# First stage of a four-stage kernel: last turns moved to other banks, front rows normalised on ScalarE one batch earlier, GpSimd's key spreading and the loads reordered

**Profile.** The page is one execution under the profiler, slowest core; times in us unless marked ns, Lnnn a source line. Parts: engine busy times, 40 slices in busy tenths (PEclk is TensorE's granted clock), DMA queues, the critical chain, the costliest instruction groups (busy, mean ns, idle before and its releaser), DMA issues. The chain is left out here.

```text
span 2176.3 us, 41600 instructions
## 1 busy us (share of the span) xinstructions
PE 2027.9 (93%) x14630; PEld 1686.5 (77%) x14630; DVE 1591.1 (73%) x4691; ACT 832.9 (38%) x1579; POOL 516.7 (24%) x500
## 2 busy tenths in 40 slices
PE   5766899999999999999999999699999999999997
PEld 4445799999999999999999999466676766666675
DVE  5764788988898889888888886566665656656563
ACT  4433321232113321332123211465656556565653
POOL 3422332133313331233223320120201112021100
PEclk9886899999999999999999999799999999999998
DMA  5550000000000000000000000211021010102100
GB/s 152 186 189 29 2 16 15 0 15 15 15 7 8 15 15 8 8 15 15 10 5 15 15 10 4 86 38 49 30 58 39 28 48 19 48 29 58 39 20 10
DMA packets 60437, 75.39 MB, mean 35 GB/s; under 512 B 5024, under 2 KB 47264, under 8 KB 60320
## 3 DMA queue, kind: packets, MB, share of 16 engines
q1 hardware_dynamic: 58144, 70.01, 10.7%
q10 hardware_dynamic: 2176, 4.19, 0.5%
HBM read 40.64 MB, written 16.78 MB: 26 GB/s over the span
## 5 line engine op out<-in xcount | busy, mean ns | idle before, releaser
L755 PE MATMUL b_bank<-key_up,key_rows 128*128 128x256 f32 x2048 | 451.1, 380 | 0.4 <-DVE key_rows L979 0.4
L755 PEld LDWEIGHTS b_bank<-key_up,key_rows 128*128 128x128 f32 x2048 | 388.1, 190 | 53.9 <-DVE key_rows L979 0.7
L56 PE MATMUL b_bank<-b_x_hi,b_key_lo 128*128 128x256 f32 x1024 | 293.0, 286 | 9.4 <-ACT key_rows L823 9.2
L1708 DVE TENSOR_REDUCE c_nmax<-c_score 128x1 f32<-128x576 f32 x256 | 191.7, 752 | 145.9 <-PE c_score L1360 145.6
L57 PE MATMUL b_bank<-b_x_lo,b_key_hi 128*128 128x256 f32 x1024 | 286.9, 280 | 0.0
L58 PE MATMUL b_bank<-b_x_hi,b_key_hi 128*128 128x256 f32 x1024 | 286.5, 280 | 0.0
L1586 ACT ACTIVATE c_probs<-c_score,c_nmax 128x576 f32<-128x576 f32 x256 | 190.0, 742 | 191.3 <-DVE c_nmax L1708 188.1
L746 PE MATMUL b_bank<-b_weigh_v,b_hot_u 128*128 128x64 f16 x4096 | 234.3, 247 | 0.2 <-DVE key_rows L979 0.2
L746 PEld LDWEIGHTS b_bank<-b_weigh_v,b_hot_u 128*128 128x128 f16 x4096 | 230.1, 125 | 3.3 <-issue 0.3
L818 ACT ACTIVATE b_expo<-b_delta 128x64 f32<-128x64 f32 x32 | 8.2, 257 | 583.4 <-DVE b_coords L907 583.4
L1378 PEld LDWEIGHTS c_turn<-ident,c_probs 128*128 128x128 f32 (+1 forms) x1280 | 140.9, 134 | 103.0 <-issue 72.8
(11 more groups left out here) (234 smaller groups left out, 3499.4 us busy)
## 6 DMA issues: line engine op xcount, KB each, us to landing
c_q_parts<-c_q_parts SPq DMA_DIRECT2D x64, 256.0 KB, 3.7
a_xa<-in_x_dram SPq DMA_DIRECT2D x8, 512.0 KB, 3.6
a_xr<-in_x_dram SPq DMA_DIRECT2D x8, 512.0 KB, 5.0
key_rows<-in_L_ffn_key_in_dram SPq DMA_DIRECT2D x8, 512.0 KB, 4.5
key_up<-in_L_ffn_key_out_dram SPq DMA_DIRECT2D x8, 512.0 KB, 5.6
x_rows<-a_x SPq DMA_DIRECT2D x8, 512.0 KB, 3.8
x_norm_t<-a_xt ACTq DMA_DIRECT2D x8, 512.0 KB, 2.8
b_x_raw<-x_norm_t SPq DMA_DIRECT2D x16, 256.0 KB, 2.7
```

What stands on the lines that cost most here:

```text
L56: pe.matmul(out, w_lo, x_hi, start=start, stop=False)
L755: last = pe.matmul(up_b[t][:, 0:D], gated[:, v, t * P:(t + 1) * P], key_up[:, v, :], start=(v == 0), stop=(v == NV - 1))
L1708: dve.tensor_reduce(out=nmax[:, k:k + 1], in_=score_v[k % 2], op=ALU.max, axis=AXXY, negate=True).then_inc(max_done.sem, 1)
```

**Starting point.**

| | before |
|---|---|
| median of 3 runs | 2176.08 us |
| profiled execution, its own time | 2178.04 us |
| its span in the trace | 2176.3 us |
| TensorE busy | 2027.9 us, 93% |
| VectorE busy | 1591.1 us, 73% |
| ScalarE busy | 832.9 us, 38% |
| GpSimd busy | 516.7 us, 24% |
| mean granted TensorE clock | 0.972 of full speed |
| first stage | 0 to about 172 us |

**Task.**

```python
def _L0_xattn_ref(v, k, q):            # 16 heads of 16; context 8 x 64 x 256
    scores = jnp.einsum('bhqd,bhkd->bhqk', split(q), split(k))
    av = jnp.einsum('bhqk,bhkd->bhqd', jax.nn.silu(scores), split(v))
    return av.transpose(0, 2, 1, 3).reshape(b, av.shape[2], -1)

x = x + _L0_xattn_ref(ctx, ctx, _layernorm(x, axis=-1))
x = x + _L0_ffn_ref(_layernorm(x, axis=-1), ...)   # first takes mean and variance over all 4096 rows
...
```

**Patch.** The last turns write `back_b` in place of `trans`, and TensorE's values of the next batch wait there for the batch statistics (`bn_taken`). `xa` has two buffers. VectorE takes the front moments of b + 3 (not b + 2) and a negated, scaled mean; ScalarE makes the front rows from it. GpSimd starts the key spreading of a step when the rows of b - 1 have been normalised. The context rows are loaded from ScalarE's queue, and the first turns wait for them alone. The store of the turned rows moves to SyncE's queue, and the further table loads are spread over steps 1 to 3.

```diff
-        xa, xr = sb("a_xa", [P, T, D]), sb("a_xr", [P, T, D])
+        xa, xr = two("a_xa", [P, T, D]), sb("a_xr", [P, T, D])
+        neg_mean = sb("a_neg_mean", [P, T])
 # SyncE
-            load_a(0)
-            sp.dma_start(ctx_rows[:, :, :], ...).then_inc(ctx_in.sem, 16)
-            [ctx_twice in two halves, on ctx_in]
-            load_a(1) ... load_r(0); load_a(2)
+            load_a(0)
+            load_a(1)
+            [ctx_twice in two halves, on pairs_in]
+            load_r(0) ... load_a(2); load_a(3)
+            for b in range(B):
                 [slices b of key_rows and key_up]
+                if 1 <= b <= len(cst["key_loads"]):
+                    sp.dma_start(*cst["key_loads"][b - 1]).then_inc(tables_in.sem, 16)
+                if b + 4 < B:
+                    load_a(b + 4)
+                if b > 0:
+                    store_turned(b - 1)
                 [store x1 of b; load_r(b + 1)]
 # GpSimd
             def step(b, p, front, ahead, far, back):
                 if ahead:
+                    if back:
+                        wait_apart(pool, rows1_done.sem, rows1_done.at(b, 0), passed.sem)
                     spread_keys(pool, b + 2, p, 0)
-                    rsqrt(var_x, rs_x, b + 2, 0, chain)
+                if far:
+                    rsqrt(var_x, rs_x, b + 3, 0, chain)
+                if ahead:
                     for c in range(1, C):
                         spread_keys(pool, b + 2, p, c)
+                    spread_values(b + 2, p)
                 rsqrt(var_1, rs_1, b, 1, chain)
-                if ahead:
-                    spread_values(b + 2, p)
 # TensorE
-            pe.wait_ge(ctx_in.sem, 48)
+            pe.wait_ge(ctx_in.sem, 16)
             def front_turn(b):
-                    pe.wait_ge(bn_taken.sem, bn_taken.at(b, c + 1 - 3 * C))
+                    pe.wait_ge(q_lo_done.sem, q_lo_done.at(b, c + 1 - C))
             def values_back(b):
-                    pe.wait_ge(x1_done.sem, x1_done.at(b, j + 1 - 2))
+                    pe.wait_ge(bn_taken.sem, bn_taken.at(b, j + 1 - C))
             def back(b):
-                    pe.wait_ge(bn_taken.sem, bn_taken.at(b, c + 1 - C))
-                        last = pe.transpose(trans[c][...], rows1[...], ident[:, :])
+                        last = pe.transpose(back_b[c][...], rows1[...], ident[:, :])
 # ScalarE
+            act.dma_start(ctx_rows[:, :, :], ...).then_inc(ctx_in.sem, 16)
+            def front_rows(b, p):
+                act.wait_ge(mean_x.sem, mean_x.at(b, 1))
+                if not isinstance(b, int) or b > 0:
+                    act.wait_ge(front_tr.sem, front_tr.at(b, 0))
+                for t in range(T):
+                    last = act.activation(rows[:, t, :], xa[p][:, t, :], ACT.Identity,
+                                          bias=neg_mean[:, t:t + 1], scale=rstd[0][:, t:t + 1])
+                last.then_inc(rows_done.sem, 1)
             def step(b, p, has_front, ahead, far, has_back):
                 [silus of b + 1; back of b - 1; attn of b]
                 if ahead:
                     queries_high(b + 2)
+                if far:
+                    front_rows(b + 3, 1 - p)
 # VectorE
             def step(b, p, has_front, ahead, far, has_back):
-                if ahead:
-                    front_moments(b + 2, chain)
-                    front_rows(b + 2)
+                if far:
+                    front_moments(b + 3, 1 - p, chain)
                 if has_back:
                     back(b - 1)
+                if far:
+                    front_means(b + 3)
                 if ahead:
                     queries_low(b + 2)
                 [x1 of b, its moments, its normalised rows]
```

More of the change, by code:

```diff
@@ L113, in attend_context @@
         gamma_beta = sb("a_gamma_beta", [P, 2, C])
-        ctx_in, gb_in, tables_in = sig("a_ctx_in"), sig("a_gb_in"), sig("a_tables_in")
-        xa_in, xr_in = sig("a_xa_in", 16), sig("a_xr_in", 16)
+        ctx_in, pairs_in, gb_in, tables_in = sig("a_ctx_in"), sig("a_pairs_in"), sig("a_gb_in"), sig("a_tables_in")
+        xa_in, xr_in = [sig(f"a_xa_in{p}", 8) for p in range(2)], sig("a_xr_in", 16)
         consts, ctx_tr, ctx_ev, passed = sig("a_consts"), sig("a_ctx_tr"), sig("a_ctx_ev"), sig("a_passed")
         ctx_lo_done = sig("a_ctx_lo_done")
-        var_x, rs_x, rows_done = sig("a_var_x", 1), sig("a_rs_x", 1), sig("a_rows_done", 1, 1)
-        front_tr, q_hi_done, q_lo_done = sig("a_front_tr", 2), sig("a_q_hi_done", 2), sig("a_q_lo_done", 2)
+        var_x, rs_x, mean_x, rows_done = sig("a_var_x", 1), sig("a_rs_x", 1), sig("a_mean_x", 1), sig("a_rows_done", 1, 1)
+        front_tr, q_hi_done, q_lo_done = sig("a_front_tr", 2), sig("a_q_hi_done", 2), sig("a_q_lo_done", 2, 2)
         keys_ready, vals_ready = sig("a_keys_ready", 2 * C), sig("a_vals_ready", 1)
@@ L127, in attend_context @@
         var_1, rs_1, rows1_done = sig("a_var_1", 1), sig("a_rs_1", 1), sig("a_rows1_done", 1)
-        last_tr, xt_done, bn_taken = sig("a_last_tr", 2), sig("a_xt_done", 2), sig("a_bn_taken", C, 3 * C)
+        last_tr, xt_done, bn_taken = sig("a_last_tr", 2), sig("a_xt_done", 2), sig("a_bn_taken", C, C)
         x1_kept, xt_kept = sig("a_x1_kept", 16, 16), sig("a_xt_kept", 16, 16)
@@ L135, in steps @@
         def steps(eng, step):
-            step(0, 0, True, True, False)
+            step(0, 0, True, True, True, False)
             with eng.Fori(0, (B - 4) // 2) as i:
[L141 to L148, removed]
+                step(2 * i + 1, 1, True, True, True, True)
+                step(2 * i + 2, 0, True, True, True, True)
+            step(B - 3, 1, True, True, False, True)
+            step(B - 2, 0, True, False, False, True)
+            step(B - 1, 1, False, False, False, True)
         def spread_keys(eng, b, p, c):
@@ L159, in links_before @@
         def links_before(b):
-            return 2 + (2 * b if not isinstance(b, int) or b <= B - 2 else B - 2 + b)
+            return 3 + 2 * b if not isinstance(b, int) or b <= B - 3 else B + b
         @block.sync
@@ L165, in load_a, with load_r, store_turned @@
             def load_a(b):
-                sp.wait_ge(rows_done.sem, rows_done.at(b, 0))
-                sp.dma_start(xa[:, :, :], at_batch(x, b)).then_inc(xa_in.sem, 16)
+                if b >= 2:
+                    sp.wait_ge(rows_done.sem, rows_done.at(b - 1, 0))
+                sp.dma_start(xa[b % 2][:, :, :], x[b, :, :].rearrange("(t p) d -> p t d", p=P)).then_inc(xa_in[b % 2].sem, 16)
+            def load_r(b):
+                if b >= 1:
+                    sp.wait_ge(x1_done.sem, x1_done.at(b, 0))
+                sp.dma_start(xr[:, :, :], x[b, :, :].rearrange("(t p) d -> p t d", p=P)).then_inc(xr_in.sem, 16)
+            def store_turned(b):
+                sp.wait_ge(xt_done.sem, xt_done.at(b, C))
+                sp.dma_start(xt_dram[:, :, b * N:(b + 1) * N].rearrange("c p n -> p c n"), xt[:, :, :]).then_inc(xt_kept.sem, 16)
             load_a(0)
-            sp.dma_start(ctx_rows[:, :, :], ctx.rearrange("b s d -> (b s) d")
-                         .rearrange("(t p) d -> p t d", p=P)).then_inc(ctx_in.sem, 16)
+            load_a(1)
             for half in range(2):
                 sp.dma_start(ctx_twice[64 * half:64 * half + 64, :, :],
-                             ctx.rearrange("b s d -> s b d")).then_inc(ctx_in.sem, 16)
-            load_a(1)
+                             ctx.rearrange("b s d -> s b d")).then_inc(pairs_in.sem, 16)
+            load_r(0)
             for k, name in enumerate(("gamma", "beta")):
@@ L179, in _ @@
                              allow_slow_non_contiguous=True).then_inc(gb_in.sem, 16)
[L181 to L186, removed]
             load_a(2)
-            def step(b, p, front, ahead, back):
-                if not isinstance(b, int) or b == 0:
-                    load_a(b + 3)
+            load_a(3)
+            for b in range(B):
                 for dst, src in ((cst["key_rows"], cst["key_in"]), (cst["key_up"], cst["key_out"])):
[L195 to L199, removed]
+                    sp.dma_start(dst[:, b * SLICE:(b + 1) * SLICE, :],
+                                 src.rearrange("(u v) d -> u v d", u=P)[:, b * SLICE:(b + 1) * SLICE, :]).then_inc(tables_in.sem, 16)
+                if 1 <= b <= len(cst["key_loads"]):
[4 more added lines that the diff above has]
+                    store_turned(b - 1)
                 sp.wait_ge(x1_done.sem, x1_done.at(b, 2))
-                sp.dma_start(at_batch(x1_dram, b), x1[:, :, :]).then_inc(x1_kept.sem, 16)
-                if front:
+                sp.dma_start(x1_dram[b, :, :].rearrange("(t p) d -> p t d", p=P), x1[:, :, :]).then_inc(x1_kept.sem, 16)
+                if b + 1 < B:
                     load_r(b + 1)
-            steps(sp, step)
+            store_turned(B - 1)
             sp.wait_ge(tables_in.sem, 16 * (2 * B + len(cst["key_loads"])))
             sp.wait_ge(x1_kept.sem, x1_kept.at(B, 0))
```

(89 more changed lines are left out.)

**Outcome.** New time over old: 0.9851, so faster.

The changed kernel took 2143.61 us, the median of 4 runs (2141.97 to 2143.89), against 2176.03 us of the kernel before (4 runs, 2174.02 to 2178.33): a ratio of 0.9851 with a 95% interval of 0.9838 to 0.9863, 32.4 us less.

A forecast was written before the change was run, and what follows sets the result against it. VectorE's order bounds the first stage's batches, afterwards ScalarE with the loop through x1. Five batches save 27 us and the start 5, 32 us less: 2144 us, range 2136 to 2156 us.

The forecast's parts named there:

- The sum: First stage: five full batches save 27 us and the start 5 us, 32 us less, giving 2144 us.
- the 27 forecast: First stage, five full batches: each goes from 17.99 to 12.6 us, saving 5 x 5.4 = 27 us.
- VectorE's order sets the pace of a batch: First stage before the change: VectorE's order of work sets the 17.99 us batch; TensorE stands 3.84 us before the front turn.
- the front's root, its rows and the clash with GpSimd's key spreading leave the chain: VectorE's chain in a batch: root's wait 1.58, front rows 2.82 and 1.8 us of slowed second normalisation go, leaving 11.8 us.
- ScalarE becomes the new limit, with the loop through x1: First stage after the change: ScalarE, with some 11.2 us of work per batch, and the x1 loop, root and last turn limit.
- banks of their own free the front turn from the statistics: First stage, TensorE: the front turn, which stood 3.84 us until VectorE took the batch statistics, no longer waits for them.
- the look one batch ahead takes the front out of the chain: First stage, VectorE's chain: counted as the root's wait, 1.58 us, and the front rows, 2.82 us, taken out.
- ScalarE's four activations take about 2.2 us: ScalarE, each batch: four activations are gained; two of that size took 1.08 us, so about 2.2 us.
- The start was predicted at 5 us: Kernel start: saves about 5 us, as TensorE's first turns stood until 13.81 us for the paired context they don't read.
- the last two batches keep their time: End of the first stage: the last two batches have no front, so nothing is saved there.
- Crowded loads and a late root, the way to 2180 us: First stage: late loads and front rows waiting for GpSimd's root keep batches at 18 us, start gain lost; slower 0.02.

**Why the prediction was right, and where it wasn't.**

The kernel went from 2176.03 to 2143.61 us; the prediction was 2144 us, within 2136 to 2156, and faster. The main cause is that the front of a batch left VectorE's order in the first stage: the five batches that have a front went from 17.96 to 12.08 us each, 29.4 us in all, and the start lost a wait of some 6 us. The sum held as a whole and not in every step, and that the total came so close is partly luck: the batches gave 2.4 us more than the 27 forecast, the start at least 1 us more than 5, the last two batches 1.1 us that were not counted, while 2.8 us were lost behind the first stage, which was taken as unchanged.

- That VectorE's order sets the pace of a batch was right before the change, and stayed right behind it, but narrowly. In a batch of the changed kernel VectorE waits only for the two roots, and with the front rows put back on VectorE, still a batch ahead, a batch took 14.1 us, though ScalarE had less to do. But the last of the five batches, in which no further front is prepared and VectorE works 2.5 us less, took only 0.4 us less, 11.68 against 12.07.
- That the front's root, its rows and the clash with GpSimd's key spreading leave the chain, 1.58, 2.82 and 1.8 us of a batch: the clash was sized well, 3.25 to 1.38 us in the trace, and taking the spreading's new wait away cost 11.7 us over the five batches. The other two left only in part. The front's root and the negated mean made of it are still in VectorE's order, with 0.76 us of waiting and 1.00 us of work, so that these two terms brought about 0.9 and 1.8 us. About 0.8 us that the sum didn't have came from the high queries, for which VectorE waits 0.3 and no longer 1.1 us. TensorE's clock has part in this: the front turn that these queries are copied from took 1.97 us in a batch before and 1.09 after, with a mean granted clock of 0.87 and 1.00 over the five batches.
- The Trainium skill, GPSIMD Engine Reference, Key points, says that GpSimd shares its SBUF interfaces with VectorE and contends with VectorE's instructions in a two-port mode or with two SBUF inputs. The trace agrees for the mean on 128x4, which has two SBUF inputs: 0.15 us alone and 1.00 us beside the key spreading; the moments took 1.40 us either way. The normalisation is slowed too, 1.38 us alone and 2.23 to 4.28 us beside the spreading; no run shows which mode it ran in.
- That ScalarE becomes the new limit, with the loop through x1, is the step that failed, as far as ScalarE goes. It was indeed busy for most of a batch, 10.2 of 12.2 us. But with half of its front rows left out the five batches took 60.45 us against 60.42, and its Silus waited longer instead. A high share of busy time was taken for a limit; what still ends last is VectorE's chain from one normalisation of x1 to the next. The loop through x1 and the last turn comes close behind it: it is what the 11.68 us of the last of the five batches follow, where VectorE waits 1.44 and 1.52 us for what hangs on the last and the front turn. TensorE was busy for a larger share still, 10.6 of 12.2 us, and waited 1.27 us for VectorE's low queries.
- That banks of their own free the front turn from the statistics, which held it for 3.84 us, was true of the order before and worth nothing after: with the last turns back in the shared banks the kernel took 2143.86 us and the five batches 60.43. The statistics came late only because the front's moments, root and rows stood ahead of them in VectorE's order.
- That the look one batch ahead takes the front out of the chain was in the sum, as the root's wait and the rows. It is the largest single part: with ScalarE making the rows in the step that turns them, a batch took 16.4 us and the kernel 2167.90 us. The parts don't add up: look-ahead, held-back spreading and rows on ScalarE, each undone alone, cost 21.5, 11.7 and 10.1 us, more than 29.4 together. In all three the granted clock fell below 1.00 again, to 0.85, 0.93 and 0.90 in the mean over the batches, so a part of each may be TensorE's; how large a part was not tried.
- That ScalarE's four activations take about 2.2 us was right, 2.08 us. No change of function tables came with them: the trace has two table loads in the first stage, at 1.35 and 14.35 us, as before the change at 0.80 and 19.80, and none in the batches. The Trainium skill, ScalarE: Activation LUTs, Table sets, says that cheap functions such as identity and copy lie in every set; the trace agrees.
- The start was predicted at 5 us. With the wait for the paired context put back alone, the first x1 was stored at 47.55 us, where three variants with the same start and without it stored it at 41.07 to 41.53: 6.0 to 6.5 us. In the changed kernel's own profile it was 8.4 us.
- That the last two batches keep their time held within 1.1 us (35.87 to 34.73 us from the sixth x1 to the second stage).
- Crowded loads and a late root, the way to 2180 us, did not come: from 63.5 to 75.7 us the transfers ran at 350 GB/s, and from 36 to 134 us no engine waited for a load. The moved store and the spread table loads were not undone alone; before the change, too, no engine waited for a load from 45 to 173 us, so nothing shows a gain by them in the batches.

Not settled is what lies behind the first stage. From the second stage's first load to the end the kernel before took 2003.2 us in its profile and the changed one 2006.0. The six variants took 2002.8 to 2008.6, with the same code there, so that the 2.8 us are no more than their spread. In all seven VectorE's group that writes `b_hot_u` has a mean of 2396 or 2397 ns, where it was 2308 before. Why it differs was not tried.

**What to carry to other kernels.**

When one engine's order sets the pace, ask of each of its instructions what the next must wait for, and move a whole sub-chain (moments, root, rows) a step ahead before moving work to another engine: the same activations on ScalarE brought 21.5 us more when made a batch earlier. A wait named by the profile (TensorE for the statistics) can be a symptom of what stands ahead of the releaser, so that a bank of its own brings nothing. An engine that is busy for 84% of a stretch isn't its limit until taking work from it shortens the stretch, and how much it shortens it tells how near the next limit is: 2.5 us less work for VectorE in one batch brought 0.4.

**What the runs showed of the hardware.**

A 128x4 operation of VectorE took 0.15 us with GpSimd idle and 1.00 us beside one key spreading of 1.04 us: it ended with the spreading, so its cost was the other engine's and not its own.

TensorE's granted clock was 0.87 in the mean from 47 to 137 us before, and 1.00 from 40 to 98 us after. Before the change it stood 3.84 us ahead of a front turn in a batch; afterwards it was idle for 1.3 us at most in the batch shown.

```profile
47.00:137.00 90.00, 62.71 (x321) 44.24 (x320) 66.84 (x151) 41.24 (x70) 37.04 (x45) 0.87 0.57 195
```

```profile
40.00:98.00 58.00, 50.74 (x313) 35.42 (x311) 42.39 (x122) 47.88 (x85) 34.97 (x43) 1.00 0.88 299
```

(One stretch each: its length, then busy us and instructions of PE, PEld, DVE, ACT and POOL, granted clock, DMA share, GB/s; first the kernel before, then the changed one.)

The clock also explains a start that differs with the same instructions. In the changed kernel's profile the first score products dropped from 0.63 to 0.39 us by 19.64 us and stayed there. In the profile with half of the front rows, whose start is the same, this came by 22.48 us, and from 29.32 to 31.88 us the products were back at 0.63, at a granted clock of 0.50 (1.2 GHz) where the changed kernel had 1.00 (2.4 GHz). The first x1 was stored at 39.02 and at 41.53 us.

```profile
18.83 0.63 PE L58 MATMUL a_bank<-a_q_hi,a_keys_hi 128*128 128x512 f32 x1
...
19.64 0.39 PE L57 MATMUL a_bank<-a_q_lo,a_keys_hi 128*128 128x512 f32 x1
...
29.03 0.39 PE L56 MATMUL a_bank<-a_q_hi,a_keys_lo 128*128 128x512 f32 x1
```

```profile
21.70 0.63 PE L56 MATMUL a_bank<-a_q_hi,a_keys_lo 128*128 128x512 f32 x1
...
22.48 0.39 PE L58 MATMUL a_bank<-a_q_hi,a_keys_hi 128*128 128x512 f32 x1
...
29.32 0.63 PE L56 MATMUL a_bank<-a_q_hi,a_keys_lo 128*128 128x512 f32 x1
```

(Timeline of TensorE, the changed kernel first.) Two runs of the same start can so differ by 2.5 us before anything else does.
